# Embedding and row projections as one pipeline of twelve windows, with parts kept in SBUF

### What does this kernel compute?

```python
x = patches(img)                                   # (32, 36, 768)
x = layernorm(x, ln1_g, ln1_b) @ W_lin + b_lin     # (32, 36, 192)
x = layernorm(x, ln2_g, ln2_b)
h = concat([cls, x]) + pos                         # 37 image rows
h = concat([h, table(x_txt)], axis=1)              # + 128 text rows
h = h + attention(layernorm(h), w_qkv, w_out)      # 12 heads; keys serve as values
h = h + top1_expert(layernorm(h), Ws, bs, W1, b1, W2, b2)   # 8 experts
```

### Which lines change?

One loop of slots takes the place of the stages before attention. In slot j TensorE transposes window j, transposes and projects tile j-1 (tile t is now the 96 rows of window t-1, tile 0 the atom table with the class row as row 119), and then multiplies window j with the patch weights. Windows are cut out by ScalarE without normalisation; the mean is taken out of the weights beforehand, and the standard deviation is applied when VectorE evicts the product. Variances of window i and tile i are computed together on GpSimd. Keys and queries of all images stay in SBUF (`ptm`, `pts`), in the order in which attention reads them; values and rows go to DRAM (`vimg`) window by window. The score products read `pts` and `ptm` in place, and `load` copies an image's moving operands from SBUF to SBUF. Loads at the start are put in another order, and the router and value columns are joined to one product. Attention and experts otherwise stay.

```diff
@@ TensorE
-            for i in range(1, 2 * G):
-                patch_transpose(i)
-                patch_embed(i - 1)
...
-            tile_transpose(0)
-            for t in range(TILES):
-                if t + 1 < TILES:
-                    tile_transpose(t + 1)
-                tile_project(t)
+            for j in range(NWIN + 2):
+                if j < NWIN:
+                    patch_transpose(j)
+                if 0 <= j - 1 < NT0:
+                    tile_transpose(j - 1)
+                if 0 <= j - 1 < NT0:
+                    tile_project(j - 1)
+                if j < NWIN:
+                    patch_embed(j)
+                if j in SMALLS:
+                    small_product(4 + SMALLS.index(j))
+            for done in (tile_k1, tile_k2, tile_q1, tile_ql, tile_qm, tile_v):
+                pe.wait_ge(done, NT0)
@@ GpSimd
+            def deviations(i):
+                parts = (((P - 8, 0, 1), (PR, 1, 2)) if i == 0 else ((PR, 0, 2),) if i < NWIN else ((PR, 0, 1),))
+                pool.wait_ge(tile_mean, i + 1)
+                if i < NWIN:
+                    pool.wait_ge(y_square, i + 1)
+                for n, a, b in parts:
+                    last = pool.tensor_scalar(varp[0:n, i, a:b], mvp[0:n, i, 1 + a:1 + b], EPS, None, ALU.add)
+                last.then_inc(dev_var, 1)
+                pool.wait_ge(dev_var, i + 1)
+                for n, a, b in parts:
+                    last = pool.tensor_tensor(rstdp[0:n, i, a:b], varp[0:n, i, a:b], halfs[0:n, a:b], ALU.pow)
+                last.then_inc(dev_rstd, 1)
+            def tile_normal(t):
+                n = tile_rows(t)
+                if t >= 2:
+                    pool.wait_ge(tile_T, t - 1)
+                pool.wait_ge(dev_rstd, t + 1)
+                pool.tensor_scalar(xnp[t % 2][0:n, :], tile_x(t), mvp[0:n, t, 0:1], rstdp[0:n, t, 0:1], ALU.subtract,
+                                   ALU.mult).then_inc(tile_norm, 1)
...
+            for j in range(NWIN + 3):
+                if j < NWIN:
+                    patch_deviation(j)
+                if 0 <= j - 1 < NT0:
+                    deviations(j - 1)
+                    tile_normal(j - 1)
...
+                if 0 <= j - 2 < NT0:
+                    tile_scale(j - 2)
+                if 0 <= j - 1 < NWIN:
+                    place(j - 1)
+                if 0 <= j - 2 < NT0:
+                    tile_second(j - 2)
@@ ScalarE
+            def y_squares(i):
+                act.wait_ge(patch_y, i + 1)
+                act.activation(square[0:PR, i % 2, :], yi[i % 2][:], ACT.Square, scale=float(D) ** -0.5,
+                               accum_out=mvp[0:PR, i, 2:3])\
+                    .then_inc(y_square, 1)
...
+            for j in range(NWIN + 4):
+                if 0 <= j - 1 < NWIN:
+                    y_squares(j - 1)
+                if j < NWIN:
+                    patch_turned(j)
...
+                if 0 <= j - 1 < NT0:
+                    tile_round(j - 1)
+                if j + 1 < NWIN:
+                    patch_window(j + 1)
+                if 0 <= j - 2 < NT0:
+                    tile_values(j - 2)
...
+                if 0 <= j - 1 < NT0:
+                    tile_firsts(j - 1)
@@ VectorE
+            def y_out(i):
...
+                dve.wait_ge(pe_patchY, i + 1)
+                dve.scalar_tensor_tensor(out=yi[i % 2][:], in0=bank[0][0:PR, 0:D], scalar=rstdi[:, i:i + 1],
+                                         in1=bias_all[0:PR, :], op0=ALU.mult, op1=ALU.add).then_inc(patch_y, 1)
...
+            for j in range(NWIN + 2):
...
+                if j + 1 < NWIN:
+                    stats_of_patches(j + 1)
+                if 0 <= j - 1 < NWIN:
+                    y_scale(j - 1)
+                if 0 <= j - 1 < NT0:
+                    tile_rest(j - 1)
+                if j < NWIN:
+                    y_out(j)
+                if j < NT0:
+                    tile_moments(j)
+                if 0 <= j - 1 < NT0:
+                    tile_stacks(j - 1)
@@ SyncE, load of an image for attention
-                sp.dma_start(st[s][:].rearrange("p w g n -> p (w g n)"), pimg[src][:, 0:3 * HG * NIMG])\
-                    .then_inc(part_in[s], 16)
-                sp.dma_start(mv[s][:, :, NAT:SK],
-                             pimg[src][:, 2 * HG * NIMG:5 * HG * NIMG].rearrange("p (w n) -> p w n", n=NIMG))\
-                    .then_inc(part_in[s], 16)
+                sp.dma_start(mv[s][:, :, NAT:SK], ptm[h][:, i, :, 0:NIMG]).then_inc(part_in[s], 16)
```

More of the change, by code:

```diff
@@ L97, in shape_constants @@
     k[:, K_IDS] = NIMG + p
-    k[:, K_IDS + 1] = p
+    k[:, K_IDS + 1] = np.where(p < NPATCH, 1 + G * (p % G) + p // G, 0)
     k[:, K_BASE:K_BASE + E] = CAP * np.arange(E)
@@ L262, in build @@
-        IH = B // 2
[L263 to L281, removed]
-        g1 = sbe("g1", [P, 2, C])
-        b1v = sbe("b1v", [P, 2, C])
@@ L284, in build @@
-        bl_all = sbe("bl_all", [P, D])
[L285 to L296, removed]
@@ L351, in build, with sba @@
         hot = [sb(f"hot{i}", [NAT, P]) for i in range(2)]
+        attend_ctx = ExitStack()
+        def sba(name, shape, dt=F32):
+            return attend_ctx.enter_context(nc.sbuf_tensor(name, shape, dt))
+        mv = [sba(f"moving{i}", [P, 3 * HG, SK], F16) for i in range(XS)]
+        V = [sba(f"v{i}", [P, 2, H, 32]) for i in range(XS)]
+        attend_ctx.close()
+        R = [sb(f"r{i}", [P, ROW + D - P]) for i in range(RS)]
+        xe = [sb(f"xe{i}", [P, 2 * P]) for i in range(2)]
+        xeh = [sb(f"xeh{i}", [P, 2, P], F16) for i in range(2)]
@@ new lines, in build, with sbe @@
+        xel = [sb(f"xel{i}", [P, P], F16) for i in range(2)]
+        hf = [sb(f"hf{i}", [P, FC, P]) for i in range(2)]
+        hh = [sb(f"hh{i}", [P, FC, P], F16) for i in range(2)]
+        hl = [sb(f"hl{i}", [P, FC, P], F16) for i in range(2)]
+        res = [sb(f"res{i}", [P, D]) for i in range(3)]
+        embed_ctx = ExitStack()
+        def sbe(name, shape, dt=F32):
+            return embed_ctx.enter_context(nc.sbuf_tensor(name, shape, dt))
+        IH = B // 2
+        xi = [sbe(f"xi{i}", [PR, C, PATCH * IMG]) for i in range(2)]
@@ new lines, in build @@
+        wlg = sbe("wlg", [P, 2 * C, D])
+        rowm = sbe("rowm", [P, 2 * C])
+        g1 = sbe("g1", [P, 2, C])
+        b1v = sbe("b1v", [P, 2, C])
+        bl_all = sbe("bl_all", [P, D])
+        bias_all = sbe("bias_all", [P, D])
+        biasm = sbe("biasm", [P, 1])
+        mean_w = sbe("mean_w", [P, P])
+        b2r = sbe("b2r", [E, D])
+        b2s = sbe("b2s", [E, D])
+        b2h = sbe("b2h", [E, D], F16)
+        b2l = sbe("b2l", [E, D], F16)
+        sti = sbe("sti", [PR, NWIN, C, 6])
@@ new lines, in build @@
+        mvi = sbe("mvi", [PR, NWIN, 2])
+        vari = sbe("vari", [PR, NWIN])
+        rstdi = sbe("rstdi", [PR, NWIN])
+        xni = [sbe(f"xni{i}", [PR, C * 2, P]) for i in range(2)]
+        xTi = [sbe(f"xTi{i}", [P, C * 2, PR]) for i in range(2)]
+        yi = [sbe(f"yi{i}", [PR, D]) for i in range(2)]
+        g2_all = sbe("g2_all", [P, D])
+        b2_all = sbe("b2_all", [P, D])
+        posr = sbe("posr", [PR, G, D])
+        cfg_s = sbe("cfg_s", [NAT, NCFG])
+        cfg2 = sbe("cfg2", [NAT + 1, 2, 32])
@@ new lines, in build @@
+        cfgT = sbe("cfgT", [32, 2, NAT + 1])
+        emb = sbe("emb", [NCFG, 2, D])
+        clsp = sbe("clsp", [2, D])
+        to_last = sbe("to_last", [2, NAT + 1])
+        txt = sbe("txt", [B, P], I32)
+        txt_f = sbe("txt_f", [B, P])
+        txt_neg = sbe("txt_neg", [B, P])
+        txtT = sbe("txtT", [P, B])
+        mask = sbe("mask", [B, NAT], F16)
+        stp = sbe("stp", [P, NT0, 6])
+        mvp = sbe("mvp", [P, NT0, 3])
+        varp = sbe("varp", [P, NT0, 2])
+        rstdp = sbe("rstdp", [P, NT0, 2])
@@ new lines, in build @@
+        stdp = sbe("stdp", [P, NT0])
+        xnp = [sbe(f"xnp{i}", [P, D]) for i in range(2)]
+        xh = [sbe(f"xh{i}", [DK, 2, NAT + 1], F16) for i in range(2)]
+        xl = [sbe(f"xl{i}", [DK, 2, NAT + 1], F16) for i in range(2)]
+        kh = [sbe(f"kh{i}", [P, HG * (NAT + 1)], F16) for i in range(2)]
+        wvl_hi = sbe("wvl_hi", [DK, 2, D + E], F16)
+        wvl_lo = sbe("wvl_lo", [DK, 2, D + E], F16)
+        b1r = sbe("b1r", [E * FC, P])
+        vt = [sbe(f"vt{i}", [PR, VW]) for i in range(G)]
@@ new lines, in build @@
+        gap = sbe("gap", [P, GAP])
+        with nc.sbuf_tensor("same", [P, B, NAT], BF16) as same:
+            pass
+        ptm = [sbe("ptm0", [P, IH, 3 * HG, NR], F16)]
+        pts = [sbe("pts0", [P, IH, 2 * HG, NR], F16)]
+        with ExitStack() as early:
+            wl = early.enter_context(nc.sbuf_tensor("wl", [P, 2, C, D], F32))
+            wqkv = early.enter_context(nc.sbuf_tensor("wqkv", [DK, 2, 2 * D], F32))
+            wdup = early.enter_context(nc.sbuf_tensor("wdup", [DK, 2, 2 * H, 2, DH], F32))
@@ new lines, in build @@
+        ptm.append(sbe("ptm1", [P, IH, 3 * HG, NR], F16))
```

(211 more changed lines are left out.)

825 lines of the change are left out of this document (282 added, 543 removed).

### Where does the old version spend its time?

One profiled execution on the slowest core, in us unless ns is written; L12 is line 12 of the kernel. 1 busy time (PEld: TensorE's weight loads), 2 busy tenths in 40 slices (PEclk: granted clock), 3 DMA queues, 4 the chain that ended last, 5 costly groups with the idle time before them and its releaser, 6 DMA issues.

```text
span 653.0 us, 26548 instructions
## 1 busy us (share of the span) xinstructions
PE 519.2 (80%) x9566; PEld 458.5 (70%) x9567; DVE 471.5 (72%) x1429; ACT 399.1 (61%) x1051; POOL 342.4 (52%) x458
## 2 busy tenths in 40 slices
PE   1688268833798899888988988973299999999994
PEld 1577268822577777777776777752199999999994
DVE  6598425343579899888988888865478778878783
ACT  0132034421778899888888877952087777777772
POOL 9457634320138888787888678787112232232232
PEclk9699759775799999999999898996599999999998
DMA  9500124552334444444444444200312222222220
GB/s 241 109 4 2 54 58 120 153 158 48 74 76 87 90 101 98 98 100 100 101 102 99 98 92 93 80 21 25 104 41 65 71 64 60 66 70 58 59 60 3
DMA packets 102915, 52.30 MB, mean 80 GB/s; under 512 B 65937, under 2 KB 98449, under 8 KB 102820
## 3 DMA queue, kind: packets, MB, share of 16 engines
q1 hardware_dynamic: 92498, 40.77, 27.4%
q0 software_dynamic: 8032, 8.38, 4.1%
q10 hardware_dynamic: 2290, 1.86, 1.2%
HBM read 34.43 MB, written 17.20 MB: 79 GB/s over the span
## 4 chain that ended last, share of the span: by engine, by line
PE 54%; POOL 10%; DVE 9%; DMA 9%; issue 8%; ACT 4%; SPq 4%; ACTq 1%; POOLq 0%; DVEq 0%
PE bank L1835 11%; PE bank L1722 6%; PE bank L1629 6%; DMA vimg<-vt 3%; PE bank L1709 3%; PE bank L1712 3%; PE bank L1813 3%; PE bank L1815 3%; PE bank L1814 3%; PE bank L1817 3%; PE bank L1818 3%; ACT pa L905 3%; DMA txt<-in_x_txt 2%; PE bank L1516 2%; PE bank L1637 2%
## 5 line engine op out<-in xcount | busy, mean ns | idle before, releaser
L854 POOL DMA_INDIRECT out<-res,r x49 | 48.5, 990 | 138.5 <-DVE res L1469 135.2
L905 ACT ACTIVATE pa<-bank,seen_now 119x468 f32<-119x468 f32 x128 | 83.2, 650 | 44.0 <-PE bank L1629 42.5
L1040 ACT ACTIVATE hf<-bank,b1T 128x128 f32<-128x128 f32 x294 | 81.4, 376 | 33.5 <-PE bank L1818 33.5
L1294 DVE TENSOR_REDUCE mxa<-bank 119x3 bf16<-119x468 f32 x128 | 81.6, 637 | 16.2 <-PE bank L1642 15.8
L1629 PE MATMUL bank<-moving,k1T 32*64 32x156 f16 (+1 forms) x768 | 70.5, 237 | 19.0 <-ACT pa L905 10.1
L1835 PE MATMUL bank<-w_hi,hh 128*128 x294 | 72.3, 246 | 0.0
L1835 PE MATMUL bank<-w_lo,hh 128*128 x294 | 72.3, 246 | 0.0
L1835 PE MATMUL bank<-w_hi,hl 128*128 x294 | 72.3, 246 | 0.0
L1462 DVE TENSOR_TENSOR hl<-hf,hh 128x384 f16<-128x384 f32 x98 | 54.6, 559 | 24.4 <-ACT hh L1045 22.7
L1629 PEld LDWEIGHTS bank<-moving,k1T 32*64 32x64 f16 (+1 forms) x768 | 43.1, 105 | 38.4 <-issue 27.3
L1642 PE MATMUL bank<-moving,qmT 32*55 32x156 f16 (+1 forms) x768 | 54.1, 246 | 19.5 <-DVE bank L1279 6.7
(11 more groups left out here) (274 smaller groups left out, 2071.3 us busy)
## 6 DMA issues: line engine op xcount, KB each, us to landing
wstage<-in_L_ffn_W SPq DMA_DIRECT2D x32, 192.0 KB
r<-routed SPq DMA_DIRECT2D x49, 96.5 KB, 1.9
wstage<-in_L_ffn_W SPq DMA_DIRECT2D x16, 288.0 KB
pimg<-pt SPq DMA_DIRECT2D x10, 416.2 KB
xi<-in_x SPq DMA_DIRECT2D x6, 576.0 KB, 12.3
part<-pimg SPq DMA_DIRECT2D x32, 83.2 KB
moving<-pimg SPq DMA_DIRECT2D x32, 83.2 KB
tok<-txtd SPq DMA_DIRECT2D x32, 59.5 KB
```

Source lines behind the costliest of these rows:

```text
L905: act.activation(pa[a.slot(2)][j][:], bank[4][0:NAT, 0:HG * SK], ACT.Exp, scale=float(D) ** -0.5 / QK_SCALE ** 2, bias=gone).then_inc(exp_ ...
L1040: last = act.activation(hf[s][:, fc, :], bank[2 + 2 * s + c][:, m * P:(m + 1) * P], ACT.Gelu, bias=b1T[:, bass.ds(ex * FC + fc, 1)], scale ...
L1294: dve.tensor_reduce(mxa[f.slot(2)][0:NAT, :, 32 * j + DH], bank[7][0:NAT, 0:HG * SK].rearrange("p (g n) -> p g n", g=HG), AX.X, ALU.max).t ...
```

### What were the times without the change?

| what | value |
|---|---|
| median of 3 executions | 663.95 us (660.58 to 664.78) |
| profiled execution, its own time | 654.91 us |
| profiled execution, span | 653.0 us |
| mean granted TensorE clock | 0.906 of full speed |
| busy: PE / DVE / ACT / POOL | 519.2 / 471.5 / 399.1 / 342.4 us |
| chain of waits: PE / POOL / DVE / DMA | 54 / 10 / 9 / 9% |
| bytes moved | 52.30 MB |

### What happened to the run time?

Run time went up by 4.8%.

The changed kernel takes 691.49 us (median of 10 executions, 689.63 to 697.25) against 660.18 us (655.76 to 666.74): the ratio is 1.048, 95% interval 1.044 to 1.053. It is slower by 31 us, and outside the range of the prediction.

A forecast was written before the change was run, and what follows sets the result against it. The prediction took the closed loop of slots before attention as the bound there: attention starts at 144 us instead of 153, its fill shortens by 4, the rest stays. 664 - 9 - 4 = 651 us, 8 in 10 between 634 and 678.

The forecast's parts named there:

- The loop: Slots before attention: each strings together patch product, eviction, squares, variance, normalisation, transpose, rounding and projections, about 9.3 us with handovers.
- The sum: Path before attention: first patch product near 27 us, eleven loops ending at 129 us, last window 15 us, attention at 144 us.
- the projections: Row projections of the tile before, on TensorE in each slot: 2.2 us, by 22.2 us for ten tiles.
- the strongest way to the other side: Slots before attention: TensorE idles, its clock falls, 3 us more a slot, 684 us in all; slower by over 1% had 0.22.
- the patch product: Window times patch weights on TensorE in each slot: 2.3 us at the mean clock.
- The first slot: Start of the slots: loops were to run from the first patch product near 27 us, each about 9.3 us.
- a gain of 9 us: Start of attention: 144 us instead of 153, taken off the kernel's time.
- the promised 13 us: Up to the end of attention's fill: 9 us from an earlier start and 4 us from a shorter fill.
- The gain of 4 us in the fill: Attention's fill: shorter by some 4 us, because four images' parts are waiting when attention starts.
- the stretch behind the last product: After the eleven loops: the last window goes alone through placing, normalisation and projection, about 15 us.

### Why was the prediction wrong?

The main cause of the loss is the order on TensorE. In a slot the row projections stand ahead of the next patch product, and they wait, through three other engines, for the product before. This closes a loop of 11.47 us a slot, with a granted clock of 0.75. With that order alone undone, the first exponential of attention came at 160.7 us instead of 197.1 (160.8 in the kernel before), and the kernel took 652.6 us instead of 691.5, 0.980 of the kernel before instead of 1.048.

- *The loop.* The prediction said that each slot strings together product, eviction, squares, variance, normalisation, transpose, rounding and projections. That is the chain of the kernel after, step by step, and at full clock its size was right: predicted 9.3 us, measured 8.98 us with TensorE kept busy by useless products.
- *The clock, the step that failed.* The sum took the projections at 2.2 us, their time at full clock (1.70 and 0.52 us with TensorE kept busy), and left a falling clock to the strongest way to the other side, at 3 us a slot and 684 us in all. That way is what happened, and its 684 us lay outside the prediction's own range, which ended at 678. The projections took 4.0 us on average (3.0 for keys and queries, 1.0 for values), the patch product 2.57 us instead of 2.3, and ten slots 114.7 instead of 93 us. Filling the waits with useless products brought the clock from 0.75 to 1.00, gave back 2.49 us a slot and brought the first exponential 22.6 us forward. TensorE's waits stood in the sum itself: of 9.3 us only some 5 were its own work, and in the kernel before the stretch from 82 to 98 us had shown a clock of 0.53 with TensorE two thirds busy. That the 2.2 us fit the full clock was in part luck: they were read from the key and query products of 111 columns alone, without the value products. The Trainium skill, in "TensorE: Matmul & The Clock Gate", section "HAM oscillation — how this bites in real kernels", tells of a similar case: short bursts of matmuls between waits for transfers, whose every round starts at the low rate. The trace agrees in part: in every slot the 36 key and query products took 2.85 to 3.06 us instead of 1.70, but the waits here are for other engines, and the tile transposes ahead of the products took 0.36 us in two slots of three, as they did at a clock of 1.00.
- *What a loop costs beside a chain.* The prediction counted the loop as the price of the pipeline and never asked whether it had to be there. With the product ahead of the projections, the same work took 6.75 us a slot at full clock in the late slots, and 8.23 us on average over eleven slots (11.49 in the kernel after). Against the late slots, of 11.47 us 2.49 are thus the clock and 2.23 the loop itself, and both go with the order. Of the 36.4 us by which the order brought the first exponential forward, the clock alone gave back 22.6.
- *The first slot.* The sum let the loop run from the first product on, 27 us. The product came at 28.1, but the second only at 50.0: 21.9 us, not 9.3. On VectorE the comparisons with the atoms and the remainder of the weights stood ahead of window 0's statistics. Taking the statistics and the remainder earlier brought the second product to 45.3 us and the kernel to 686.7 us, so some 4 to 5 of the 12.6 us are that. In the rest, the chain shows GpSimd preparing value weights and positions from 35.15 to 38.63 us, and the first key and query products, of 120 columns, at 3.76 us; neither was changed by itself.
- *When attention began before.* The prediction read 152.8 us, the end of a load, as the start of attention, and from this a gain of 9 us. The timeline of VectorE in the kernel before shows attention's maxima from 141.87 us on:

```profile
141.87 0.65 DVE L1286 TENSOR_REDUCE mxb<-bank 128x3 bf16<-128x468 f32 x1 [0.74 <-PE bank L1649]
...
147.09 0.65 DVE L1294 TENSOR_REDUCE mxa<-bank 119x3 bf16<-119x468 f32 x1 [0.69 <-PE bank L1642]
153.51 0.65 DVE L1286 TENSOR_REDUCE mxb<-bank 128x3 bf16<-128x468 f32 x1 [5.77 <-PE bank L1649]
```

  The maxima of the first step were over by 147.8 us, and the 5.77 us before 153.51 were a wait inside the fill. So even a start of the maxima at 144 us, as predicted, would have been 2 us later than before, and the promised 13 us were at most 3. The gain of 4 us in the fill was right: from the first maximum to the first exponential took 19.0 us before (141.9 to 160.8) and 14.0 after (183.1 to 197.1).
- *The sum again.* Maxima were predicted from 144 us on and began at 183.1: the first product 1.1, the first slot 12.6, ten slots 21.7 and the stretch behind the last product 3.4 us (18.4 instead of 15) make 38.8 of these 39.1 us. The misread start of the kernel before, 153 instead of 141.9 us, adds 11.1 us to the miss.

### What carries over to other kernels?

When stages that used to follow each other are joined in one loop, go once around it: an engine that takes step A ahead of step B in its program, while A waits for the last B through other engines, makes the slot the sum of all their times. Where TensorE waits in such a loop, price its work at both levels of the clock (here 9.0 and 11.5 us a slot), and look for the order that overlaps the waits before anything is made faster. And find the start of the next stage by its first operation, not by the end of the longest piece in the chain.

### What did the runs show of the hardware that was not expected?

- The clock changed in a pattern of three slots. The patch products of successive slots took 3.31, 2.27, 1.97, 3.34, 2.29, 1.96 and 3.36 us, the slots 12.4, 10.9 and 10.8 us in turn, at a granted clock of 0.64, 0.82 and 0.81; the key and query products stayed between 2.85 and 3.06 us. TensorE's longest single wait in a slot was 1.8 to 3.1 us, and 3.6 us in the last. What sets the pattern was not tried.
- With TensorE kept busy before attention, attention itself took longer: 280.7 us from the first exponential to the last instead of 270.3, and its stretches of 50 us between 250 and 450 us show a clock of 0.97, where the kernel after shows 1.00. The attention code is the same. Without useless products, a clock of 0.97 also came up inside attention, in single stretches: from 300 to 350 us where only the comparisons and statistics of the start were moved. Whether the useless products, the chip or chance brought this about was not tried.
- Small GpSimd operations vary: adding a constant to one column of 96 rows took 0.22 us at 126.97 us, and 0.99 and 1.11 us at the start (33.49 and 38.61 us), while VectorE was working on wide operands. One of these VectorE operations, a comparison of 952 columns, took 3.32 us (from 36.33 us) beside a GpSimd addition of 1152 columns, and 1.08 us at 33.32 us. That the two engines held each other up would explain both; it was not tried.
